# Graph attention block: four of ten attentions by node halves, and every engine's calls in another order

### What does this kernel compute?

```python
h = relu(layernorm(x))                              # x: [16, 512, 256]
# L0: 4 attention heads, then a fifth attention over their joined outputs
Wh   = einsum('bnf,hfo->bhno', h, W)
e    = leaky(f1[:, :, :, None] + f2[:, :, None, :])  # f1, f2 = Wh . a
attn = softmax(where(adj > 0, e, -1e9), axis=-1)     # [.., 512, 512]
h    = elu(einsum('bhnm,bhmo->bhno', attn, Wh))
out  = elu(attention_again(join_heads(h), adj, W_out, a_out))
y    = relu(out @ w1 + b1) @ w2 + b2 + out
x    = x + layernorm(y) * gamma + beta
# L1: one round of messages
h    = relu(layernorm(x))
x    = x + deg * (h @ Wi.T + b) + adj @ (h @ Wj.T)
```

### What does the change do?

Units 0, 7, 8 and 9 (`SPLIT`) are cut by node halves. The transposes of one half of the nodes go into two banks as soon as that half is normalised; the high and low parts of that half follow; and the attention of that half needs only them. Before, only the products of units 8 and 9 were cut so, and waited for all four transposed tiles. For units 7 and 8 the maximum and the inverse now come in halves as well. In units 0 and 7 the products have 256 columns where they had 512, and there are twice as many.

The lists of all engines are put in another order, and idle products go from 76 to 35: 28 stood before `spread_first_vectors`, now 20; 16 stood between the last attention of unit 8 and `ffn_up(0, 0)`, now 4 stand after it. The other idle products of the first stage are 11 where there were 32. The diff, cut to the parts that matter:

```diff
+SPLIT = (0, 7, 8, 9)
...
-            if UNITS[n][1] == OUT:
+            if n in SPLIT:
...
         def halves(n, half=1):
 
-            return half + 1 if n == 0 else n + 2 + (half if n == LAST else 0)
+            return n + sum(m < n for m in SPLIT) + (half + 1 if n in SPLIT else 1)
+
+        def probs(n, part, i):
+
+            bank = psum(tr_step(n), i)
+            if n in SPLIT:
+                half, c = divmod(i, 2)
+                return pT[part][:, cols(c, 2), cols(half, N // 2)], bank[:, :].rearrange("p (j i) -> p j i", j=2)
+            return pT[part][:, i, :], bank[:, :]
 
...
-            def last_transposes():
-                p = pp[P_SLOT[LAST]]
-                to = [bank("tr_last", jt, probs_lo, NT * LAST + jt + 1) for jt in range(NT)]
-                for t in range(NT):
-                    pe.wait_ge(unit_normalised, NT * LAST + t + 1)
+            def half_transposes(n, half):
+
+                p = pp[P_SLOT[n]]
+                to = [bank(tr_step(n), 2 * half + c, probs_lo, NT * n + 2 * half + c + 1) for c in range(2)]
+                for tt in range(2):
+                    t = 2 * half + tt
+                    pe.wait_ge(unit_normalised, NT * n + t + 1)
                     for jt in range(NT):
-                        last = tp(to[jt][:, cols(t)], p[:, t, cols(jt)], ident[:, :])
-                        if t == NT - 1:
+                        last = tp(to[jt // 2][:, cols(2 * (jt % 2) + tt)], p[:, t, cols(jt)], ident[:, :])
+                        if tt == 1 and jt % 2 == 1:
...
-            def output_attention(n, half):
-
-                b = UNITS[n][0]
+            def half_attention(n, half):
+
+                b, u = UNITS[n]
+                if n:
+
+                    pe.wait_ge(elu_made, KC * (n - 1) + half + 1)
+                elif half == 0:
+
+                    pe.wait_ge(unit_masked, NT)
+                else:
+
+                    pe.wait_ge(values_lo_made, 2 * head_count(0, 1) + 1)
                 for jt in range(NT):
-                    if jt == 0:
-
-                        pe.wait_ge(elu_made, KC * (n - 1) + half + 1)
-                    if half == 0:
-                        if jt % 2 == 0:
-                            pe.wait_ge(outval_lo, 2 * b + jt // 2 + 1)
-                        pe.wait_ge(probs_lo, NT * n + jt + 1)
+                    if jt % 2 == 0:
+                        if half == 0:
+                            pe.wait_ge(*((outval_lo, 2 * b + jt // 2 + 1) if u == OUT else
+                                         (values_lo_made, 2 * head_count(b, u) + jt // 2 + 1)))
+                        pe.wait_ge(probs_lo, NT * n + 2 * half + jt // 2 + 1)
                     for ot in range(KC):
-                        last = split3(ps[OT[half]][:, cols(ot, N // 2)], cut(WM, ALL, jt, cols(ot)),
+                        last = split3(ps[OT[half]][:, cols(ot, N // 2)], cut(WM if u == OUT else values(b, u), ALL, jt, cols(ot)),
                                       cut(pT, ALL, jt, cols(half, N // 2)), jt == 0 and ot == 0, jt == NT - 1)
                     if half == 1:
                         last.then_inc(unit_attended, 1)
...
             idle_first(8)
             idle_first(4)
             idle_first(8)
-            idle_nodes(1, 8)
             spread_first_vectors()
-            idle_scales(4)
+            idle_first(4)
             make_hT(0)
-            idle_nodes(0, 6)
             first_row()
             project_first(0)
+            idle_nodes(1, 4)
             project_first(1)
-            idle_first(4)
-            idle_scales(4)
+            weigh(1)
             project(0, 1, 0)
-            weigh(1)
+            weigh(2)
             project(0, 1, 1)
-            weigh(2)
             weigh(3)
-            idle_attention(4)
+            half_transposes(0, 0)
             feature_rows(0)
-            transposes(0, 0)
             project(0, 2, 0)
+            feature_columns(0)
             spread(1)
-            transposes(0, 1)
+            half_transposes(0, 1)
             project(0, 2, 1)
-            feature_columns(0)
-            idle_between(3)
+            half_attention(0, 0)
+            spread(2)
+            idle_first(3)
             make_hT(1)
-            attention(0, 0)
-            spread(2)
-            attention(0, 1)
-            idle_between(3)
+            half_attention(0, 1)
             project(0, 3, 0)
             transposes(1, 0)
             spread(3)
-            idle_between(4)
             transposes(1, 1)
             attention(1, 0)
             attention(1, 1)
...
             attention(6, 1)
+            half_transposes(7, 0)
             out_project(1, 1)
-            transposes(7, 1)
-            attention(7, 0)
-            attention(7, 1)
+            half_transposes(7, 1)
+            half_attention(7, 0)
+            half_attention(7, 1)
             out_project(1, 2)
-            transposes(8, 0)
-            transposes(8, 1)
+            half_transposes(8, 0)
+            half_transposes(8, 1)
             out_project(1, 3)
-            output_attention(8, 0)
+            half_attention(8, 0)
             spread(9)
-            output_attention(8, 1)
+            half_attention(8, 1)
+            ffn_up(0, 0)
             idle_output(4)
-            idle_output(4)
-            idle_output(4)
-            idle_output(4)
-            ffn_up(0, 0)
+            half_transposes(9, 0)
             ffn_up(0, 1)
-            last_transposes()
             ffn_down(0, 0)
-            output_attention(9, 0)
+            half_transposes(9, 1)
+            half_attention(9, 0)
             ffn_down(0, 1)
-            output_attention(9, 1)
+            half_attention(9, 1)
             make_h3T(0, 0)
...
             def prob_hi(n, jt):
                 act.wait_ge(unit_transposed, NT * n + jt + 1)
-                if n:
+                if n and n not in SPLIT:
                     act.wait_ge(unit_attended, NT * (n - 1) + jt + 1)
-                copy(pT[0][:, jt, :], psum(tr_step(n), jt)[:, :]).then_inc(probs_hi, 1)
+                elif n and n - 1 in SPLIT and jt < 2:
+                    act.wait_ge(half_attended, SPLIT.index(n - 1) + 1)
+                elif n:
+                    act.wait_ge(unit_attended, NT * (n - 1) + 2 * (jt % 2) + 2)
+                copy(*probs(n, 0, jt)).then_inc(probs_hi, 1)
...
             leaky(9, (0, 1))
-            leaky(9, (2,))
-            out_values(1, 0)
+            elu_hi(8, 0)
             elu_exp(8, 1)
-            elu_hi(8, 0)
             exps(9, (0,))
             exps(9, (1,))
+            out_values(1, 0)
+            out_values(1, 1)
             elu_hi(8, 1)
-            out_values(1, 1)
+            ffn_relu(0, 0)
+            leaky(9, (2,))
+            relu_hi(0, 0)
+            prob_hi(9, 0)
             leaky(9, (3,))
             exps(9, (2, 3))
-            ffn_relu(0, 0)
-            relu_hi(0, 0)
...
             first_node_statistics(0)
+            first_node_shifts(0)
             first_node_statistics(1)
-            first_node_shifts(0)
             split_avec()
             first_node_shifts(1)
             weigh_first()
             split_first_wa()
+            make_mask(0)
             lo_hT(0, 0)
             lo_hT(0, 1)
-            make_mask(0)
-            make_mask(1)
             masked(0, 0)
             rows_with_edges(0)
+            make_mask(1)
+            masked(0, 1)
...
             masked(9, 0)
-            masked(9, 1)
             elu(8, 0)
             maximum(9, 0)
+            masked(9, 1)
             maximum(9, 1)
-            out_values_lo(1, 0)
             elu(8, 1)
             inverse(9, 0)
+            normalise_rows(9, (0, 1))
+            out_values_lo(1, 0)
             out_values_lo(1, 1)
-            normalise_rows(9, (0, 1))
+            prob_lo(9, 0)
             inverse(9, 1)
             normalise_rows(9, (2, 3))
-            prob_lo(9, 0)
+            ffn_statistics(0, 0)
             prob_lo(9, 1)
             prob_lo(9, 2)
-            ffn_statistics(0, 0)
             prob_lo(9, 3)
             scale_y(0, 0)
```

More of the change, by code:

```diff
@@ L605, in attention @@
                     for ot in range(KC):
-                        if jt == 0 and n:
+                        if jt == 0:
                             pe.wait_ge(elu_made, KC * (n - 1) + ot + 1)
@@ L645, in out_project @@
                         for k in range(KC):
-                            if half == 0 and tt == 0:
+                            if unit(h, b) in SPLIT:
+                                if tt == 0 and k == 0:
+                                    pe.wait_ge(elu_lo_made, KC * unit(h, b) + half + 1)
+                            elif half == 0 and tt == 0:
                                 pe.wait_ge(elu_lo_made, KC * unit(h, b) + k + 1)
@@ L772, in _ @@
             attention(3, 1)
-            transposes(4, 1)
             out_project(0, 2)
             project(1, 2, 1)
-            project(1, 3, 0)
+            transposes(4, 1)
```

(182 more changed lines are left out.)

105 lines of the change are left out of this document (45 added, 60 removed).

### Where does the old version spend its time?

How to read it: one execution, slowest core, us unless ns; L and a number is a source line. 1 busy time by engine, 2 the same in 40 slices (tenths; PEclk the granted TensorE clock), 3 DMA queues, 4 the chain that set the end, 5 groups by cost and what they waited for, 6 DMA issues and landing times.

```text
span 191.8 us, 3740 instructions; the slowest of 8 cores (190.4 to 191.8 us)
## 1 busy us (share of the span) xinstructions
PE 183.5 (96%) x1265; PEld 168.0 (88%) x1265; DVE 144.9 (76%) x376; ACT 134.7 (70%) x284; POOL 108.8 (57%) x151
## 2 busy tenths in 40 slices
PE   3999999999999999999999999999969999999994
PEld 3989898878998998898989989899968997899794
DVE  2399999989778795933898865569765998898462
ACT  3529979979799978997899677872799157532310
POOL 4502299734239775458276867469689576725300
PEclk9999999999999999999999999999999999999999
DMA  4899000079600400000000400360000000000024
GB/s 125 256 298 355 14 0 3 2 194 94 183 0 0 109 5 0 2 0 3 0 0 0 111 1 0 111 186 36 2 0 3 0 0 3 0 0 0 0 73 151
DMA packets 5474, 11.13 MB, mean 58 GB/s; under 512 B 968, under 2 KB 2896, under 8 KB 5328
## 3 DMA queue, kind: packets, MB, share of 16 engines
q1 hardware_dynamic: 5456, 10.90, 20.9%
HBM read 9.85 MB, written 1.05 MB: 57 GB/s over the span
## 4 chain that ended last, share of the span: by engine, by line
PE 74%; POOL 10%; DVE 6%; issue 5%; ACT 4%; ACTq 0%; POOLq 0%
PE banks L426 20%; PE banks L428 19%; PE banks L427 19%; PE banks L581 7%; PE banks L454 4%; POOL Wo_lo L1806 3%; POOL Wp_lo L1788 2%; DVE pT_lo L1327 1%; POOL Wo_hi L1804 1%; ACT p L921 1%; DVE xb L1402 1%; POOL xb L1811 1%; DVE stats L1235 1%; POOL rstd L1736 1%; PE banks L590 1%
## 5 line engine op out<-in xcount | busy, mean ns | idle before, releaser
L1327 DVE TENSOR_TENSOR pT_lo<-banks,pT_hi 128x512 fp32r<-128x512 f32 x40 | 26.0, 684 | 12.2 <-ACT pT_hi L843 11.8
L1283 DVE CUSTOM_DVE_ANT_0 q<-mask,banks,some 128x512 f32<-128x512 bf16 x36 | 24.9, 741 | 6.8 <-PE banks L545 5.8
L921 ACT ACTIVATE p<-p,nm 128x512 f32<-128x512 f32 x40 | 28.5, 720 | 0.5 <-DVE rinv L1317 0.5
L843 ACT ACTIVATE pT_hi<-banks 128x512 fp32r<-128x512 f32 x40 | 21.7, 594 | 6.7 <-PE banks L581 6.6
L1715 POOL TENSOR_TENSOR h_lo<-yb,h_hi 128x512 fp32r<-128x512 f32 x14 | 18.0, 1294 | 13.9 <-ACT h_hi L843 13.9
L1710 POOL TENSOR_SCALAR yb<-yb 128x512 f32<-128x512 f32 x20 | 12.5, 637 | 20.4 <-ACT yb L946 20.4
L581 PE MATMUL banks<-ident,p 128*128 128x128 f32 x144 | 19.1, 274 | 0.3 <-DVE pT_lo L1327 0.3
L426 PE MATMUL banks<-Wo_hi,h_hi 128*128 128x256 f32 x64 | 18.6, 291 | 0.0
L428 PE MATMUL banks<-Wo_hi,h_lo 128*128 128x256 f32 x64 | 18.1, 283 | 0.0
L427 PE MATMUL banks<-Wo_lo,h_hi 128*128 128x256 f32 x64 | 18.0, 281 | 0.0
L581 PEld LDWEIGHTS banks<-ident,p 128*128 128x128 f32 x144 | 16.2, 140 | 1.6 <-DVE pT_lo L1327 0.7
(11 more groups left out here) (214 smaller groups left out, 610.1 us busy)
## 6 DMA issues: line engine op xcount, KB each, us to landing
p<-adj SPq DMA_DIRECT2D x2, 512.0 KB, 7.3
xb<-x SPq DMA_DIRECT2D x2, 512.0 KB, 9.6
p<-L_gnn_W_out SPq DMA_DIRECT2D x1, 1024.0 KB, 13.1
turned_heads<-W_heads_turned SPq DMA_DIRECT2D x1, 768.0 KB, 10.5
xa<-x SPq DMA_DIRECT2D x2, 256.0 KB, 2.8
y<-L_gnn_W_heads SPq DMA_DIRECT2D x2, 256.0 KB, 6.8
yb<-L_gnn_W_heads SPq DMA_DIRECT2D x2, 256.0 KB, 10.4
xa<-adj_turned SPq DMA_DIRECT2D x1, 512.0 KB, 5.3
```

What stands on the lines that cost most here:

```text
L843: return nc.scalar.activation(out_ap, in_ap, ACT.Copy)
L921: nc.scalar.activation(p[:, t, :], p[:, t, :], ACT.Exp, bias=nm[:, n % 2, t:t + 1], accum_out=rsum[:, t:t + 1]).then_inc(unit_exp, 1)
L1283: nc.vector.tensor_tensor_reduce(out=q[:, t, :], in0=mask[:, t, :], in1=psum("row", n)[:, :], scale=some[:, t:t + 1] if n else 1.0, scalar ...
L1327: tt(pT[1][:, jt, :], psum(tr_step(n), jt)[:, :], f32(pT[0][:, jt, :]), ALU.subtract).then_inc(probs_lo, 1)
```

### What were the times without the change?

| | |
|---|---|
| time, median of 3 | 194.29 us (194.28 to 195.84) |
| time of the profiled execution | 193.96 us |
| its span on the slowest core | 191.8 us (cores: 190.4 to 191.8) |
| busy: TensorE / VectorE / ScalarE / GpSimd | 183.5 / 144.9 / 134.7 / 108.8 us |
| busy as a share of the span | 96 / 76 / 70 / 57 % |
| granted TensorE clock | 1.0 on all cores |
| chain that ended last | TensorE 74%, GpSimd 10%, VectorE 6%, issue 5%, ScalarE 4% |

### What was expected?

TensorE was taken as the bound for most of the span, without waits from 41 to 138 us, so only the ends could gain: 194.3 - 0.9 (start) - 1.3 (late) = 192.1 us, range 190.0 to 194.4.

### Did it help?

Change in run time: -0.86%.

The changed kernel took 193.11 us (median of 13 runs) against 194.29 for the kernel before; the ratio of the two is 0.9914, 95% interval 0.9886 to 0.9943: faster by 0.9%, 1.7 us of 194.29 with 1.1 to 2.2 inside the interval. The medians lie 1.2 us apart, which is inside it too. In some executions of either kernel one or more cores run at a lower granted clock and take longer; such executions are left out of the ratios, and such cores out of the means. The profiled execution took 192.62 us, its span on the slowest core is 190.5 us (191.8 before).

What follows compares the result with a forecast made beforehand.

Steps and rivals of the forecast that it cites:

- faster by over 1%: Whole kernel: outcome given chance 0.56, against 0.37 for within 1% and 0.07 for slower by over 1%.
- the 2.2 us of the sum: Whole kernel: the start's 0.9 us and the late stage's 1.3 us, taken together from 194.3 us.
- The prediction's late term: After unit 8: unit 9's transposes by halves, feed-forward products in the gap, attention right behind the second eight; 1.3 us gained.
- The new order can win nothing in the middle: From 41 to 138 us: TensorE never waits and its work is all real and stays, so no gain.
- that cutting units 0 and 7 costs nothing: Products of units 0 and 7: cutting leaves the columns the same, so nothing was counted for it.
- The forecast's other side, new waits in the middle: Mainly units 7 and 8: two or three new waits of 1 us outweigh both ends' gains, giving 195.5 us; no separate chance.
- The term for the start, 0.9 us: First 41 us: fewer idle products let spreading start 1.7 us earlier; transposes and high parts move less, so 0.9 us gained.
- 28 idle products ending at 9.21 us: Start: idle products hold TensorE from 2.91 to 9.21 us, 0.225 us each; with 20, spreading can start at about 7.4.
- the attention vectors were taken to be ready at 6.54 us: Start: split attention vectors ready at 6.54 us, VectorE then standing 2.63 us until TensorE has spread them.
- a start that is earlier by some time is kept until TensorE takes over at 41: From about 9.5 to 41 us: VectorE is the full engine (9.93 of 10 us), so an earlier start is kept.
- which the prediction had named as moving less: Before the first row: first nodes' transposes and ScalarE's high parts move less than the 1.7 us, so 0.9 us was taken.

Runs made afterwards that it cites:

- the kernel with both statistics first: The changed kernel with VectorE's first lines as in the kernel before, both halves' statistics ahead of the first shift; ratio to the kernel before 0.9921 (0.9889 to 0.9953).

### Why was the prediction right, and where its sum was not?

The forecast was 192.1 us within 190.0 to 194.4, with the largest chance on faster by over 1%. Measured were 193.11 us and a ratio of 0.9914 (0.9886 to 0.9943): the direction and the range hold, the gain is 0.9%, below the 1% that was thought likelier, and below the 2.2 us of the sum.

- **The main cause of the 0.9% is the late stage, by two moves that work only together.** Unit 9's transposes are made by node halves, with ffn_up(0, 1) and ffn_down(0, 0) between them, and unit 8's ELU is put ahead on VectorE, ScalarE and GpSimd, so that the first feed-forward product, ffn_up(0, 0), starts 5.0 us after unit 9's row is spread instead of 6.7. Unit 9's attention then starts 13.2 us after the row instead of 14.4. With the sixteen transposes put back together, it starts after 14.5 us and the kernel's ratio is 0.9986 (0.9966 to 1.0007); with the cut alone, in the kernel before, after 14.6 us and the ratio is 1.0039 (1.0012 to 1.0065). The prediction's late term, 1.3 us by halves with the feed-forward products in the gap, named the cut and was right in size up to the attention (1.2 us); that the earlier ELU is needed for it, it did not say, and of the 1.2 us only 0.7 were left at the first gather. The second move was not tried in parts: the kernel with the cut alone also lacks the cut of unit 8 and the new order of its exponentials.

- **"The new order can win nothing in the middle" holds in sum only; that cutting units 0 and 7 costs nothing does not.** From unit 1's attention to unit 8's transposes TensorE has no wait in either kernel, and that stretch grew from 84.38 to 84.61 us on the mean of eight cores. That fits unit 7: 48 products 0.119 us apart for 24 products 0.228 us apart, 0.24 us, though no kernel has that cut alone. Columns alone didn't give the time: a product of 256 columns takes more than half of one of 512. The next stretch, to the spreading of unit 9's row, gives it back: 7.81 us before, 7.50 changed. There the projection behind unit 8's transposes reads unit 7's ELU. In kernels with the old order it takes 7.7 us on most cores and up to 8.8 on single ones, where TensorE waits 0.7 to 0.8 us for the low parts of that ELU; with the new order and unit 7 cut it takes 7.5 on every core at the full clock. The prediction had neither. The forecast's other side, new waits in the middle, showed only where unit 7 was made whole again within the new lists: TensorE then waited 1.47 us for an ELU, the stretch took 87.1 us and the kernel 196.66 us.

- **The term for the start, 0.9 us, is the step that failed.** It measured 0.2 us in the mean of the cores (unit 1's attention from 41.64 to 41.45 us) and 0.5 us between the slowest ones. With the first 40 us of all engines put back the ratio was 0.9946 (0.9923 to 0.9969), so the stage is worth about 0.3% with the cut of unit 0 in it, which costs 0.3 us in the old order. Three parts of the reasoning were off.

  First, 28 idle products ending at 9.21 us was read from one core; on another core of the same execution they took 5.06 us where this one had 6.30, and VectorE's first product started there at 8.24.

  Second, the attention vectors were taken to be ready at 6.54 us as before, but VectorE's new order waits 0.84 us for GpSimd, and on four of the eight cores its second shift of 128x2 numbers takes 1.2 us instead of 0.16, lying beside GpSimd's Wp_lo; the first vector product starts at 8.8 to 9.35 us on these and at 8.1 to 8.5 on the other four, in the mean at 8.7 as before.

  Third, and this decides, "a start that is earlier by some time is kept until TensorE takes over at 41" is wrong, for two reasons. In the kernel before with eight idle products removed and nothing else, the first vector product came 0.5 us earlier and unit 1's attention 0.2, ratio 0.9997 (0.9966 to 1.0028): VectorE then waited 0.2 to 0.5 us for ScalarE's high part of the transposed nodes, which the prediction had named as moving less.

  With VectorE's old first lines in the changed kernel, the product came 0.7 us earlier and the attention 0.1 us or less: behind that product, VectorE of six of eight cores then waited for the adjacency or the nodes, 0.7 to 1.7 us in sum, where in the kernel before no core's VectorE does. In the changed kernel itself it waits for them on five of eight cores, 0.2 to 0.9 us. What the stage gained, it gained by the new order behind the first product, which is 0.4 to 0.5 us shorter where no transfer is waited for; the prediction had no term for that.

- **The 0.5 us given back after unit 9's attention was in no term.** From there to the first gather it took 21.61 us before and 22.11 changed. With the transposes together it took 22.0, with the cut alone 21.8, so the cut has a share of about 0.2 us and the new order of the last stage one of about 0.3. Which call of that order does it wasn't tried, and stays open.

- **That the time lies in the range proves little.** The range of 190.0 to 194.4 us takes in the time of the kernel before, 194.29. At the first gather the mean gain is 1.0 us: 0.2 from the start, 0.1 from the middle and 0.7 net from the late stage, where the forecast had 0.9, nothing and 1.3. The direction rests on a step that held, the late stage; its size in the sum did not hold.

### What carries over to other kernels?

When an engine waits for a long chain, cutting the chain's last step pays only if there is ready work to put between the halves, and that work must be made ready by the other engines first: try the cut and the reordering together, since each alone can measure as nothing or as a loss. Before counting an earlier start as a gain, look for what the engine needs next and when that comes, another engine's result or an input, and look at all cores: a wait that does not show in the old profile can appear as soon as the compute gets ahead of it. And calls ordered for a cut step should not be kept when the step is made whole.

### What did the runs show of the hardware?

A tiny VectorE operation can take as long as a GpSimd operation beside it, and which of the two starts first decides. In the changed kernel the second shift of 128x2 numbers took 1.22 to 1.24 us on cores 0, 2, 3 and 5, where GpSimd's Wp_lo had started 0.07 us ahead of it, and 0.16 us on cores 1, 4, 6 and 7, where Wp_lo started 0.26 to 0.46 us behind it. Core 2 has 7.66 and 7.59 us for the two starts (above); core 4, VectorE and GpSimd:

```profile
7.56 0.16 DVE L1260 SCALAR_TENSOR_TENSOR shift<-mv,rstd 128x2 f32<-128x2 f32 x1 [0.16 <-POOL rstd L1740]
...
8.02 1.28 POOL L1809 TENSOR_TENSOR Wp_lo<-y,Wp_hi 128x512 fp32r<-128x512 f32 x1 [0.49 <-ACT Wp_hi L854]
```

With the shift moved ahead of Wp_lo, in the kernel with both statistics first, it took 0.15 to 0.17 on all cores. In the kernel before, a 128x2 operation of unit 0's maximum took 1.2 us on all eight cores (1.21 at 15.55 us on the slowest one, beside a Wp_lo of 15.45 to 16.74); in the changed kernel that operation takes 0.16, and the one ahead of it 0.47. The Trainium skill, SBUF — State Buffer, section "SBUF: two separate sides", states that VectorE and GpSimd hold a pair of ports by an exclusive lock, for a whole instruction, when the VectorE operation has two inputs in SBUF and the GpSimd one reads there. Both operations here are of that kind, and the trace agrees: 1.22 us beside 1.27.

The first idle products vary in time from core to core within one execution: 28 of them took 5.06 us on core 5 of the kernel before and 6.30 on core 6. TensorE's timeline of core 5, then windows of core 5 and of core 6 (both kernel before; the first pair of figures is TensorE's busy time and products, 1.00 is the granted clock):

```profile
2.91 5.06 PE L454 MATMUL banks<-ident_r 128*128 128x256 f32 x28 [2.91 <-ACT ident_r L843]
```

```profile
7.00:9.00 2.00, 2.00 (x20) 2.00 (x19) 0.76 (x5) 1.57 (x4) 1.29 (x1) 1.00 0.97 293
7.00:9.00 2.00, 2.00 (x11) 2.00 (x11) 0.00 (x0) 1.50 (x3) 1.28 (x1) 1.00 1.06 301
```

The products are of two speeds, and the cores differ in when they pass from one to the other. On core 5 the idle products start 0.213 us apart up to the fifteenth and 0.12 us apart from there on; on core 6 all 28 are 0.213 us apart. Late in the kernel the interval is 0.12 (sixteen in 2.06 us). The granted clock reads 1.00, the 2.4 GHz level, in the rows of all these stretches, so the slow start does not show in it. What sets the moment isn't shown.
